# A vision kernel's loads, patch embedding, token norm and first projection put into one block

**Trace summary.** One profiled execution on the slowest core, in us unless ns is written; L12 is line 12 of the kernel. 1 busy time (PEld: TensorE's weight loads), 2 busy tenths in 40 slices (PEclk: granted clock), 3 DMA queues, 4 the chain that ended last, 5 costly groups with the idle time before them and its releaser, 6 DMA issues. The chain is left out here.

```text
span 1805.5 us, 29845 instructions
## 1 busy us (share of the span) xinstructions
PE 1202.3 (67%) x8232; PEld 913.2 (51%) x8232; DVE 971.1 (54%) x4651; ACT 434.7 (24%) x1188; POOL 701.2 (39%) x753
## 2 busy tenths in 40 slices
PE   3949987536567877706777725878878783059990
PEld 3934774326356877705667722344444472036660
DVE  4563553888587333352334439299999755301114
ACT  2614222420012211202222212433433311012220
POOL 1120030000466557717767741166776530310005
PEclk8969986556578977958788866966676685579995
DMA  8000201000123655555546635000000000143314
GB/s 275 1 0 1 71 2 55 0 1 1 51 62 82 187 149 166 155 193 138 137 131 185 188 126 169 0 2 2 2 2 2 2 1 0 37 127 118 88 43 117
DMA packets 119472, 138.41 MB, mean 77 GB/s; under 512 B 19204, under 2 KB 99972, under 8 KB 119332
## 3 DMA queue, kind: packets, MB, share of 16 engines
q1 hardware_dynamic: 98612, 93.59, 17.9%
q0 software_dynamic: 18976, 40.20, 7.4%
q10 hardware_dynamic: 1744, 2.92, 0.5%
HBM read 105.34 MB, written 31.31 MB: 76 GB/s over the span
## 5 line engine op out<-in xcount | busy, mean ns | idle before, releaser
L1349 POOL DMA_INDIRECT ring<-xn_rows,source x98 | 103.4, 1055 | 233.8 <-DVE source L1222 183.9
L1388 PE MATMUL bank<-tail,ring 128*96 x900 | 158.7, 313 | 43.4 <-issue 40.6
L1422 DVE COPY arena<-bank 96x256 f32 x225 | 94.8, 421 | 153.6 <-PE bank L1388 135.7
L1388 PE MATMUL bank<-arena,ring 96*128 x900 | 144.7, 311 | 35.4 <-issue 32.3
L1388 PEld LDWEIGHTS bank<-arena,ring 96*128 96x128 f32 x900 | 134.6, 225 | 38.8 <-issue 38.7
L1388 PEld LDWEIGHTS bank<-tail,ring 128*96 128x96 f32 x900 | 126.5, 191 | 50.6 <-issue 46.4
L1836 DVE MAX8 tail<-tail 128x8 f32<-128x49 f32 x900 | 106.7, 194 | 46.9 <-ACT tail L1898 46.9
L1369 PE MATMUL bank<-ident,ring 128*96 128x128 f32 (+1 forms) x294 | 74.1, 325 | 82.0 <-DMA ring<-hidden_rows,source 66.9
L1422 DVE COPY tail<-bank 128x128 f32 x225 | 65.7, 292 | 115.9 <-PE bank L1388 105.4
L1349 POOL DMA_INDIRECT ring<-hidden_rows,source x98 | 92.5, 944 | 69.1 <-DMA hidden_rows<-arena 39.5
L1357 POOL DMA_INDIRECT fk_parts<-ring,target x98 | 94.9, 969 | 49.4 <-ACT ring L1441 30.2
(11 more groups left out here) (283 smaller groups left out, 2577.0 us busy)
## 6 DMA issues: line engine op xcount, KB each, us to landing
ring<-L_ffn_f_know SPq DMA_DIRECT2D x225, 96.0 KB
ring<-L_ffn_r_know SPq DMA_DIRECT2D x225, 96.0 KB, 2.6
ring<-rk_parts SPq DMA_DIRECT2D x24, 384.0 KB, 3.7
arena<-L_ffn_w SPq DMA_DIRECT2D x16, 576.0 KB
arena<-x SPq DMA_DIRECT2D x4, 1920.0 KB, 16.4
moe_in<-zeros SPq DMA_DIRECT2D x1, 3072.0 KB, 12.8
arena<-moe_in SPq DMA_DIRECT2D x8, 384.0 KB
moe_out<-arena POOLq DMA_DIRECT2D x8, 384.0 KB, 5.2
```

Source lines behind the costliest of these rows:

```text
L1349: pool.indirect_dma_start(out=self.x[:, t % X_RING, :], out_offset=None, in_=self.rows, in_offset=bass.IndirectOffsetOnAxis(ap=self.m.sour ...
L1388: mm = pe.matmul(m.bank[2 + s % 4][0:self.op, o * WINDOW:(o + 1) * WINDOW], self.w[:, s % W_RING, h, o * self.op:(o + 1) * self.op], self. ...
L1422: dve.tensor_copy(self.product_of[:, :, bass.ds(begins[s % LOADS], WINDOW)], m.bank[2 + s % 4][0:self.op, 0:self.oh * WINDOW].rearrange("q ...
```

**Starting point.**

| | before |
|---|---|
| median of 3 runs | 1807.45 us |
| profiled execution, its own time | 1807.26 us |
| span of the profiled execution | 1805.5 us |
| first block of loads ends, first matmul | 21.8 us |
| last matmul of `token_norm` begins | 184.11 us |
| first matmul of group attention | 185.20 us |
| TensorE busy, whole span | 1202.3 us (67%) |
| VectorE busy | 971.1 us (54%) |
| mean granted TensorE clock | 0.756 |

**Computes.**

```python
y = layernorm(patches, ln1_g, ln1_b)          # over 768 numbers
y = y @ W + b                                 # 768 -> 192
h = layernorm(y, ln2_g, ln2_b)                # over 192 numbers
x = layernorm(h)                              # no gain, no shift
q, k, v = split(x @ W_qkv + b_qkv)            # 192 -> 3 * 192
# ... group attention on q, k, v and W_gp; routing needs the normalised emb_fk, emb_rk
```

**Patch.**

`load_constants`, `patch_tokens` and `token_norm` become one block, `front`. Its loads are issued on two queues: the patches by SyncE, the patch weights and rows by ScalarE. The raw patches are transposed; the mean is taken out by centring the weights over the 768 rows (one operation per chunk of the weights multiplies by the gain and adds the negative mean), and the reciprocal root multiplies the projected row together with the bias. ScalarE no longer normalises patches. All engines run an unrolled schedule by tile: slot t transposes patch tile t+1, transposes tile t-10 of the third norm, does up to two pieces of the query and key projection and projects patch tile t. Pieces left after slot 24 rotate over banks 0 to 3, the earlier ones use bank 7. The second norm is two operations of VectorE per tile where it was one per tile and two per group. The copies of W_gp beside the keys are made chunk by chunk, and queries and keys lie together by chunk. The normalising of the embeddings moves into the middle.

```diff
+def load_token_rows(act, m, a):
+    s = m.sems
+    for dst, src in ((m.w_tok[:, :, :], a["L0_tok_W"].rearrange("(c q) d -> q c d", q=P)), (m.g1[:, :], a["L0_tok_ln1_g"]),
+                     (m.b1[:, :], a["L0_tok_ln1_b"])):
+        act.dma_start(dst, src).then_inc(s["c_tok"], 16)
+    for name, dst in (("L0_tok_b", m.r_btok), ("L0_tok_ln2_g", m.r_g2), ("L0_tok_ln2_b", m.r_b2)):
+        act.dma_start(dst[:, :], row_to_all(a[name], D)).then_inc(s["c_rows"], 16)
...
+def front(nc, p, m, a):
...
+     shifted, part, stats, passed, spread) = [p.sem("tok_" + n) for n in (
+         "folded", "means_ready", "bias_ready", "centre_ready", "x_part", "x_stats", "x_step", "turned", "xt_ready", "y_ready", "y_scaled",
+         "y_part", "y_stats", "y_step", "centred", "shifted", "part", "stats", "passed", "spread")]
+    X_AHEAD = GROUP + 2
+    LN_LAG = 2 * GROUP
+    ln = LayerNorm(p, m, "n0", stats, [6 if t < TILES - LN_LAG else 4 + t % 3 for t in range(TILES)])
...
+    bn_y = m.bn[:, 64:64 + GROUP * 6].rearrange("q (j n) -> q j n", j=GROUP)
+    xt_ps = [(m.bank[2 * u], m.bank[2 * u + 1]) for u in range(2)]
+    y_ps = [m.bank[4 + u][:, 0:D] for u in range(2)]
+    pieces = [[] for _ in range(TILES + LN_LAG)]
+    todo = [(c, o) for c in range(IMAGES // GroupProjection.PER) for o in range(4)]
+    for slot in range(TILES + LN_LAG):
+        while todo and GroupProjection.tiles_of(todo[0][0]) <= slot - LN_LAG and len(pieces[slot]) < 2:
+            pieces[slot].append(todo.pop(0))
+    pieces.append(todo)
...
+        @block.sync
+        def _(sp):
+            load_patches(sp, m, a)
+            load_later(sp, m, a)
+        @block.vector
+        def _(dve):
+            def x_row(t):
+                g, j = divmod(t, GROUP)
+                if j == 0:
+                    dve.wait_ge(s["c_x"][g], 16 if g < TURNS - 1 else 48)
+                    if g:
+                        dve.wait_ge(x_stats, g)
+                for h in range(2):
+                    ins = dve.bn_stats(bn_x[:, j, 6 * h:6 * h + 6], m.x_all[:, t, h * 384:(h + 1) * 384])
+                if j == GROUP - 1:
+                    ins.then_inc(x_part, 1)
+                    dve.wait_ge(x_part, g + 1).then_inc(passed, 1)
+                    for i in range(GROUP):
+                        ins = dve.bn_aggr(m.mv[:, g * GROUP + i, :], bn_x[:, i, :])
+                    ins.then_inc(x_stats, 1)
+            def y_row(t):
+                g, j = divmod(t, GROUP)
+                if j == 0:
+                    dve.wait_ge(x_step, 2 * g + 2)
+                dve.wait_ge(y_ready, t + 1)
+                dve.scalar_tensor_tensor(m.h[:, t, :], y_ps[t % 2], m.rstd[:, t:t + 1], m.r_btok[:, :], ALU.mult, ALU.add)\
+                    .then_inc(y_scaled, 1)
+            def y_statistics(g):
+                dve.wait_ge(y_scaled, (g + 1) * GROUP).then_inc(passed, 1)
+                if g:
+                    dve.wait_ge(stats, g)
+                for j in range(GROUP):
+                    ins = dve.bn_stats(bn_y[:, j, :], m.h[:, g * GROUP + j, :])
+                ins.then_inc(y_part, 1)
+                dve.wait_ge(y_part, g + 1).then_inc(passed, 1)
+                for j in range(GROUP):
+                    ins = dve.bn_aggr(m.mv2[:, g * GROUP + j, :], bn_y[:, j, :])
+                ins.then_inc(y_stats, 1)
+            def centre(g):
+                dve.wait_ge(y_step, 2 * g + 2)
+                for t in range(g * GROUP, (g + 1) * GROUP):
+                    ins = dve.scalar_tensor_tensor(m.h[:, t, :], m.h[:, t, :], m.mv2[:, t, 0:1], m.r_g2[:, :], ALU.subtract,
+                                                   ALU.mult)
+                ins.then_inc(centred, 1)
+            def shift(g):
+                dve.wait_ge(centred, g + 1).then_inc(passed, 1)
+                for t in range(g * GROUP, (g + 1) * GROUP):
+                    ins = dve.scalar_tensor_tensor(m.h[:, t, :], m.h[:, t, :], m.rstd2[:, t:t + 1], m.r_b2[:, :], ALU.mult,
+                                                   ALU.add)
+                ins.then_inc(shifted, 1)
+            def h_statistics(g):
+                dve.wait_ge(shifted, g + 1).then_inc(passed, 1)
+                for j in range(GROUP):
+                    ins = dve.bn_stats(bn_y[:, j, :], m.h[:, g * GROUP + j, :])
+                ins.then_inc(part, 1)
+                dve.wait_ge(part, g + 1).then_inc(passed, 1)
+                for j in range(GROUP):
+                    ins = dve.bn_aggr(m.mv[:, g * GROUP + j, :], bn_y[:, j, :])
+                ins.then_inc(stats, 1)
+            dve.wait_ge(s["c_tok"], 48)
+            dve.wait_ge(means_ready, 1)
+            dve.tensor_scalar(m.w_mean, m.bank[6][:, 0:D], -1.0 / PATCH, None, ALU.mult).then_inc(centre_ready, 1)
+            dve.wait_ge(centre_ready, 1)
+            dve.wait_ge(bias_ready, 1)
+            for c in range(PCH):
+                ins = dve.scalar_tensor_tensor(m.w_tok[:, c, :], m.w_tok[:, c, :], m.g1[:, c:c + 1], m.w_mean, ALU.mult, ALU.add)
+            ins.then_inc(folded, 1)
+            dve.wait_ge(s["c_rows"], 48)
+            dve.tensor_tensor(m.r_btok[:, :], m.r_btok[:, :], m.bank[7][:, 0:D], ALU.add).then_inc(centre_ready, 1)
+            for t in range(X_AHEAD):
+                x_row(t)
+            dve.wait_ge(centre_ready, 2)
+            for t in range(TILES):
+                g, j = divmod(t, GROUP)
+                y_row(t)
+                if t + X_AHEAD < TILES:
+                    x_row(t + X_AHEAD)
+                if g and j == 0:
+                    centre(g - 1)
+                if g and j == 1:
+                    shift(g - 1)
+                if g and j == 2:
+                    h_statistics(g - 1)
+                if g and j == GROUP - 1:
+                    ln.rows(dve, g - 1)
+                if j == GROUP - 1:
+                    y_statistics(g)
+                if t == GROUP:
+                    emb.squares(dve)
+                if t == GROUP + 2:
+                    emb.normalise(dve)
+                if t == LN_LAG - 1:
+                    emb.take(dve)
+            centre(TURNS - 1)
+            shift(TURNS - 1)
+            h_statistics(TURNS - 1)
+            ln.rows(dve, TURNS - 1)
+            dve.wait_ge(s["c_ffn0"], m.n_ffn0)
         @block.gpsimd
         def _(pool):
...
+            def rstd(mv, out, ready, step, g):
+                pool.wait_ge(ready, g + 1)
+                rstd_of_variance(pool, m, mv, out, slice(g * GROUP, (g + 1) * GROUP), GROUP, step, 2 * g)
+            set_constants(pool, m)
+            rstd(m.mv, m.rstd, x_stats, x_step, 0)
+            qk.scale_bias(pool)
+            given = 0
+            for g in range(TURNS + 1):
+                if g + 1 < TURNS:
+                    rstd(m.mv, m.rstd, x_stats, x_step, g + 1)
+                if g:
+                    ln.rstd(pool, g - 1)
+                if g < TURNS:
+                    rstd(m.mv2, m.rstd2, y_stats, y_step, g)
+                if g == 0:
+                    emb.norms(pool)
+                while given < IMAGES // qk.PER and (g == TURNS or any(
+                        (given, 0) in slot for slot in pieces[0:max(0, g * GROUP - 1)])):
+                    qk.spread(pool, given)
+                    given += 1
+        @block.scalar
+        def _(act):
+            def lift(t):
+                act.wait_ge(turned, t + 1)
+                if t >= 2:
+                    act.wait_ge(y_ready, t - 1)
+                act.activation(m.xt_patches[t % 2][:, 0:4 * P], xt_ps[t % 2][0][:, :], ACT.Copy)
+                act.activation(m.xt_patches[t % 2][:, 4 * P:6 * P], xt_ps[t % 2][1][:, 0:2 * P], ACT.Copy).then_inc(xt_ready, 1)
+            load_token_rows(act, m, a)
+            lift(0)
+            for slot in range(TILES + LN_LAG + 1):
+                if slot + 1 < TILES:
+                    lift(slot + 1)
+                if 0 <= slot - LN_LAG < TILES:
+                    ln.lift_tile(act, slot - LN_LAG)
+                for c, o in pieces[slot]:
+                    qk.take(act, c, o)
         @block.tensor
         def _(pe):
...
+            def turn(t):
+                if t % GROUP == 0:
+                    pe.wait_ge(s["c_x"][t // GROUP], 16 if t // GROUP < TURNS - 1 else 48)
+                if t >= 2:
+                    pe.wait_ge(xt_ready, t - 1)
+                for c in range(PCH):
+                    mm = pe.transpose(xt_ps[t % 2][c // 4][:, c % 4 * P:(c % 4 + 1) * P], m.x_all[:, t, c * P:(c + 1) * P],
+                                      m.ident[:, :])
+                mm.then_inc(turned, 1)
+            def project(t):
+                pe.wait_ge(xt_ready, t + 1)
+                if t >= 2:
+                    pe.wait_ge(y_scaled, t - 1)
+                for c in range(PCH):
+                    mm = pe.matmul(y_ps[t % 2], m.xt_patches[t % 2][:, c * P:(c + 1) * P], m.w_tok[:, c, :],
+                                   start=(c == 0), stop=(c == PCH - 1))
+                mm.then_inc(y_ready, 1)
```

(199 more changed lines are left out.)

222 lines of the change are left out of this document (36 added, 186 removed).

**Predicted.** The prediction took TensorE, where fed, to bound the first 185 us: from 24 us, about 130 us of work to 154, less 12, plus 8 and 5, ends near 155, 30 us earlier, giving 1777 us (80% between 1760 and 1798).

**Outcome.** The edit saved 1.1% of the run time.

The kernel after takes 1787.5 us (median of 16 runs, 1775.96 to 1796.4), the kernel before in runs beside it 1807.61 us (1792.76 to 1823.98). The ratio is 0.9891, with a 95% interval of 0.9867 to 0.9915: faster by 1.1%, some 20 us.

What follows compares the result with a forecast made beforehand.

Steps and rivals of the forecast that it cites:

- both long waits: TensorE's idle 21.8 us behind the block of loads and 23.9 us at the token norm's start; claimed both go away.
- The first projection: At the start, after loads, two rows of products, centring and first patch statistics: TensorE projects from about 24 us.
- the first scaled row: In the patch tiles: VectorE scales the first projected row at about 31 us.
- the estimate was 12: Load of the patch weights: 12 us after issue beside the patches, against 5.6 us alone at the queue's head.
- The forecast of 155 us: End of the block ahead of group attention: near 155 us instead of 185, 30 us earlier.
- the 1777 us: Forecast time of the whole kernel, 80% between 1760 and 1798 us.
- the rows of TensorE up to 130 us: TensorE's work in the block: 55.1 + 21.9 + 8.3 + 44.4 us, about 130, ending at 154 us.
- taken 12 us off: Query and key projection: pieces averaged 524 ns, in part at low clock after the gap; some 12 us less.
- gave back 8 us: First ten slots: no pieces fill TensorE and VectorE leads, at 3.3 us per tile; costs about 8 us.
- The 5 us for the last group's chain of norms: At the block's end: the last group's chain of norms adds about 5 us.
- The strongest way to the slower side: Patch tiles: two banks make each slot a 7.4 us chain, ending at 216 us, kernel 1838 us; slower over 1%: 0.06.

**Why the kernel became faster, and why by less than was forecast.**

The main cause: up to group attention, the first block that the change leaves as it was, TensorE stands still for 33.2 us instead of 56.9, while its work stays (130.8 against 128.3 us). Of the two long waits before, 21.8 us for the block of loads and 23.9 us for the first normalised rows, 14.3 and 3.0 us are left; 9.3 us of new waits came in the middle, where TensorE transposes the embeddings of the routing. Attention begins 21.2 us earlier, at 164.0 instead of 185.2 us, and the kernel takes 0.9891 of its time.

Where the 21.2 us come from, by what the runs changed (one execution each; two executions of the same code had drifted 1.3 us apart within this part):

| kernel | attention begins | TensorE idle before it |
|---|---|---|
| before | 185.2 us | 56.9 us |
| after, loads in an own block and norms behind the patches | 173.5 us | 47.5 us |
| after, loads in an own block | 168.7 us | 38.9 us |
| after, norms behind the patches | 167.2 us | 41.7 us |
| after | 164.0 us | 33.2 us |
| after, norms behind the patches, embeddings' transpose at the end | 163.7 us | 37.0 us |
| after, GpSimd's late copies held back | 160.3 us | 32.4 us |
| after, embeddings' transpose at the end | 155.5 us | 28.1 us |

With both the early start and the weaving (the second and third norm, their transposes and the query and key projection made between the patch tiles) undone, 11.7 us of the gain are left; the two bring the other 9.5 us together. The early start alone is worth 4.7 us: with the loads back in their own block the first matmul came 6.2 us later. The weaving is worth 3.2 us as it stands, and 8.2 us where the embeddings don't stand in TensorE's queue (155.5 against 163.7 us). That is the trade that the outcome hides: weaving takes a wait of 14.5 us off TensorE, and the embeddings in the middle put 9.3 us of waits there, against 3.5 us with the norms behind the patches.

The 11.7 us that are left were not taken apart by a run: 9.4 us are less idle time (56.9 against 47.5 us), the rest is shorter work. Three differences are read from the traces, argued and not shown. The block of loads is shorter, 20.3 against 21.8 us, as the weights are issued on another queue than the patches. The raw patches are transposed before their statistics are known: behind its first products TensorE waits 3.5 us (1.6 + 1.9) for its first tiles in the kernel with both parts undone, 6.5 (5.1 + 1.4) before. And the wait for the first normalised rows is shorter, 14.6 against 23.9 us: from the first centring to these rows VectorE takes 11.3 us (104.31 to 115.58) with both parts undone and 18.5 us (107.31 to 125.79) before. In both kernels it makes two groups in that time, but in the kernel before the first one ran beside GpSimd's copies of W_gp:

```profile
107.31 6.57 DVE L459 TENSOR_SCALAR h<-h,mv,rstd 128x192 f32<-128x192 f32 x5 [2.20 <-remote]
...
107.85 5.62 POOL L605 COPY arena<-ring 96x3136 f32<-96x3136 f32 x2
...
119.01 1.54 DVE L459 TENSOR_SCALAR h<-h,mv,rstd  x5 [0.41 <-DVE mv L231]
...
125.79 1.56 DVE L504 TENSOR_SCALAR tail<-h,mv,rstd  x5 [0.40 <-POOL rstd L211]
```

Five centrings took 6.57 us there; in the next group, without the copies, they took 1.54. That such copies slow VectorE was shown in the last group of the new kernel, where holding GpSimd's copies back took five centrings from 2.83 to 1.74 us; for the start of the norm it is argued from these rows, and no run of the new kernel makes the copies whole again.

Point by point:

- The forecast said that TensorE sets the end where it is fed, and that both long waits would shrink; that was right. The first projection was forecast for 24 us and came at 23.0, the first scaled row for 31 and came at 29.7. The weights landed after 11.0 us; the estimate was 12.
- The forecast of 155 us for the end of this part, 30 us of gain, was 9 us too early, and the 1777 us were some 10 us too few. It had added the rows of TensorE up to 130 us and taken 12 us off, because the query and key projection would no longer run at the low clock that followed the old wait. This step failed: that projection took 49.1 us after the change and 46.4 before. Two things were wrong in it. The mean of one record (524 ns before, 519 after) isn't its cost, because the records overlap. In the timeline of the kernel before, 32 of them at full clock took 10.77 us, 0.337 us each:

```profile
173.50 10.77 PE L622 MATMUL bank<-tail,ring 96*96 96x392 f32 x32 [0.47 <-ACT tail L523]
```

  At that pace the 122 records that took 44.4 us need 41.1; so 3.3 us were to be had, not 12. And the low clock came back: the granted clock was 0.54, 0.50 and 0.50 in the stretches behind the new waits of 4.3, 5.0 and 3.0 us.
- A second error hid part of the first. The rows of TensorE overlap too, so their sum of 130 us was too high: behind the start-up, TensorE was busy for 124.1 us before the change and for 123.4 after it (the number behind the length of the stretch; first row before, second after):

```profile
26.50:185.20 158.70, 124.06 (x629) 95.68 (x630) 85.78 (x280) 71.08 (x133) 31.04 (x45) 0.87 0.10 25
23.00:164.04 141.04, 123.41 (x619) 96.27 (x618) 79.47 (x282) 46.54 (x106) 30.78 (x49) 0.93 0.13 33
```

  So the forecast's 118 us (130 - 12) were 5.4 too few, its 13 us of waits and late rows (8 + 5) were 4.3 too few against 17.3 measured; its first projection, 1.0 us too late, works the other way. That makes 8.7 of the 9 us.
- The embeddings weren't in the sum at all. The change moved their transpose into TensorE's queue between two patch tiles, where a wait holds everything behind it. With only that transpose moved to the end of the block, attention began 8.5 us earlier, at 155.5 us. That this is the forecast's 155 is partly luck, since the 12 us that it took off were not there.
- The forecast gave back 8 us for VectorE's pace in the first ten tiles, where no pieces of the projection fill TensorE. This was of the right kind and somewhat too much: with the embeddings at the end, TensorE waits 3.7 us for VectorE's rows in the slot of the eleventh tile, and the low clock follows there too (the projection behind it takes 4.05 us instead of 2.12), 5.6 us in all. The 5 us for the last group's chain of norms were about right: a wait of 3.0 us, and eight records behind it that took 5.43 us instead of 2.8. Holding GpSimd's copies back took some 2.4 us of it away.
- The strongest way to the slower side, tiles that run as a chain of 7.4 us each because only two banks hold projected rows, didn't come: TensorE waited once for a scaled row, 1.9 us, and tiles without pieces took 2.6 us.

**What to carry to other kernels.**

Ask of every small job that moves into a busy engine's queue which other engine it waits for: the embeddings' transpose takes 0.3 us, and its place between two tiles cost 8.5. Price a pipelined engine by the length of a full run of records, not by the mean of one (0.337 us against 519 ns here), and add to each new wait of TensorE the slow clock behind it. Don't add up the busy times of groups that overlap (TensorE was busy for 124.1 us where the sum said 130). Where single executions of unchanged code differ by 25 us, read a change of 20 us at the point where its stage ends, and remember that this point carries noise too, 1.3 us here.

**What the runs showed of the hardware.**

Low clock followed even a short wait: behind a wait of 3.0 us for the last group's rows the granted clock was 0.50 for 5.6 us of work, and with GpSimd's copies held back, which cut that wait to 1.7 us, the mean over the 4.3 us behind it was 0.60. The stretch behind the start of group attention, the same work in eight executions, took between 1609.0 and 1634.6 us.
